# Audio tower with routed experts: expert tiles from two tables, eight of them laid out after five of the eight groups, and a scatter that runs on into the expert phase

## The chip, the cores and the metric

One core of a Trainium2 chip runs the whole kernel in one launch. The metric is the device time of that launch in microseconds (us), lower is better.

## What is computed

The input is 64 sequences of 125 frames with 64 features. A convolution over 5 frames (a product with 320 by 128 weights), ReLU and a batch norm over all 64 x 121 = 7744 tokens give h. Then come two residual blocks:

```
h = batchnorm(relu(window5(x) @ W.T + b))
h = h + attention(layernorm(h))     # 8 heads of 16, rotary q; V serves as keys and values; + its own input
h = h + moe(layernorm(h))           # 4 groups of 4 experts, hidden 512, silu(x @ W1) * (x @ W3) @ W2
```

The routing takes one or two of four groups and, in each, one or two of four experts, so that a token goes to one to four experts. With this input the reference's routing makes 15,014 pairs of a token and an expert. By expert they are 1365, 235, 776, 1376, 213, 503, 522, 511, 2146, 1308, 2008, 1882, 791, 204, 653 and 521, or in tiles of 512 rows 3, 1, 2, 3, 1, 1, 2, 1, 5, 3, 4, 4, 2, 1, 2 and 2: 37 tiles.

## The kernel before

**Head.** The convolution runs in 16 chunks of four sequences: TensorE (PE), ReLU on ScalarE (ACT, L849), statistics on VectorE (DVE, L963). Beside it GpSimd (POOL) splits the fp32 expert weights into a rounded high part and a rest (L588, L590), five of 16 experts ahead of the batch norm and eleven in the attention steps; SyncE (SP) loads raw weights (L459) and stores the halves (L465). POOL also makes the inverse root of the batch norm (L597, L599).

**Attention.** A step n works on sequence n: scores, row minimum (DVE, L1029), exponentials (ACT, L869), transposes, product with V. Around it sequences n+5 to n-8 are in other stages: layer norm 1 of n+4, output projection and layer norm 2 of n-5, the normalised row xn2 of n-6 (DVE, L1051), logits of n-8. Both layer norms of a step get their inverse root from POOL (L607, L609), and DVE waits for it one step later. ACT copies each xn2 row into xn_all (L905). Every engine works through its own instructions in order; semaphores join them.

**Routing.** Eight sequences are a group; group g is routed in steps n = 16 + 8g + v with v from 0 to 7, DVE doing parts 1 to 7 at v = 1 to 7 and part 0 of the next group at v = 7 (closer together in groups 5 and 6, and all at once at v = 0 in group 7, step 72). `counted` sets the step in which PE counts the picks. Then ACT (L911) and DVE (L1197 to L1204) fill a stage buffer with the group's rows and slots, and POOL issues 32 indirect DMAs (L628), each of which writes 121 rows of 592 B to their places in the DRAM buffer `routed`: five in most steps, six, eight and then 32 near the end. There are two stage buffers.

**Tables.** After the last group DVE works out the tiles of every expert (L1215 to L1249): the expert and first row of each tile, and begins_i, which says whether a tile begins another expert than the one before. SP writes padding rows behind each expert's last row (L483).

**Expert phase.** 38 tiles of 512 rows run (37, rounded up to even), four to a round (`tiles`). SP loads a tile's weights (L500, 1.5 MB) and rows (L510), PE transposes the rows (L797), forms gate, up and down products from three fp32r products each (L783 to L785) and transposes back (L813). DVE reads each row's weight and token id (`weights`, L1266 to L1272) and writes four blocks of scaled results (L1282) into a ring of four tiles. POOL adds each block to `out` with an indirect DMA (L652). Three lines set the order there:

```
if since(t, ROWS):                     # weights() on DVE, at chunk 1 of tile t
    dve.wait_ge(added[u % 2], adds_before(t, u) - 16 * SUB)       # the adds of tile t - 4 have landed
pool.wait_ge(added[(u - 1) % 2], adds_before(t - 1, u - 1) + begins)   # add_rows
```

With begins = 64 (a new expert) POOL waits until the adds of the tile before have landed, with 0 it doesn't; tile 1 always waits. L618 is a marker instruction ahead of each group of scatters and each tile's adds.

Of the kernel before, what the change touches and what calls it, by code (L numbers as in the profile page):

```python
# [23 lines left out]
D = 128  # L24
# [38 lines left out]
UNUSED = 2 * PICKED * R * SEQ  # L63
# [4 lines left out]
LOOP_GROUPS = (1, 5)  # L68
STEP_FIRST, STEP_END = -5, BATCH + R + 1
SCATTERS = PICKED * R  # L70
SPLIT_FIRST = 5

LAST, NEXT_TO_LAST, THIRD_LAST = ROUTES - 1, ROUTES - 2, ROUTES - 3
# [19 lines left out]
def parts_of(g, v):  # L95

    if is_group(g, LAST):
        when = {0: (1, 2, 3, 4, 5, 6, 7)}
    elif is_group(g, NEXT_TO_LAST):
        when = {0: (1,), 1: (2, 3, 4), 3: (5, 6, 7)}  # L100
    elif is_group(g, THIRD_LAST):
        when = {1: (1,), 2: (2, 3), 3: (4,), 4: (5, 6), 5: (7,)}
    else:
        when = {i: (i,) for i in range(1, R)}
    parts = [(g, part) for part in when.get(v, ())] if routed_group(g) else []
    return parts + ([(g + 1, FIRST_PART)] if v == R - 1 and routed_group(g + 1) else [])


def counted(g, v):

    at = 2 if is_group(g, NEXT_TO_LAST) else 3 if is_group(g, THIRD_LAST) else 4
    return routed_group(g) and not is_group(g, LAST) and v == at


def staged(g, v):

    for group, at in ((LAST, 0), (NEXT_TO_LAST, 3), (THIRD_LAST, 5)):
        if is_group(g, group) and v == at:
            return [g]
    late = is_group(g, LAST) or is_group(g, NEXT_TO_LAST)  # L120
    return [g - 1] if v == 0 and not late and not is_group(g, THIRD_LAST) and routed_group(g - 1) else []


def staged_in_front(g, v):

    return [g - 1] if v == 0 and is_group(g, THIRD_LAST) else []


def stage_buffer(g):

    return 1 if is_group(g, LAST) or is_group(g, THIRD_LAST) else 0


def scatters_of(g, v):

    def share(group, i, n):
        per = -(-SCATTERS // n)
        first, end = i * per, min((i + 1) * per, SCATTERS)
        return [(group, first, end)] if routed_group(group) and 0 <= first < end else []
    if is_group(g, LAST):  # L140
        return share(g, 0, 1)
    if is_group(g, NEXT_TO_LAST):
        return share(g - 1, v + 1, 5) if v < 4 else share(g, v - 4, 4)
    if is_group(g, THIRD_LAST):
        return share(g - 1, v, 7) if v < 7 else share(g, v - 7, 5)
    return share(g - 1, v - 1, R - 1)


def ds(at, n):
    return bass.ds(at, n)  # L150


def audio_tower(nc, x_t, conv_w, col_params, row_params, rope_tab, attn_w, route_w, expert_w, out):
    routed = nc.dram_tensor("routed", (UNUSED + EXPERTS * CAP + TILE, ROW), F32, kind="Internal").ap()
    halves_w = nc.dram_tensor("halves_w", (EXPERTS, P, 2 * W_COLS), F32, kind="Internal").ap()
    with ExitStack() as ctx:
# [8 lines left out]
        conv_sb_at = -(-nc.sbuf_base // 32) * 32  # L165
# [20 lines left out]
        y_all = conv_in[:, 0:N_TOK]  # L186
        resid_all = sb("resid", [P, BATCH * D])
        resid = resid_all[0:SEQ, :].rearrange("p (b d) -> p b d", d=D)
        xn_all = sb("xn_all", [P, BATCH * D])
# [54 lines left out]
        slots = [sb(f"slots{i}", [SEQ, PICKED * R], U32) for i in range(2)]  # L244
        unused_rows = sb("unused_rows", [SEQ, 2, PICKED * R])
        stages = [sb(f"stage{i}", [SEQ, R, ROW]) for i in range(2)]
        tok_id = sb("tok_id", [SEQ, R])
        pad_rows = sb("pad_rows", [P, SUB, ROW])

        tile_no = sb("tile_no", [P, TABLE])  # L250
# [4 lines left out]
        last_tile = sb("last_tile", [P, EXPERTS])  # L255

        more_tiles_i = sb("more_tiles_i", [P, 4], I32)
        tile_row_i = sb("tile_row_i", [P, TABLE], I32)
        tile_e_i = sb("tile_e_i", [P, TABLE], I32)
        begins_i = nc.alloc_sbuf_tensor_at("begins_i", [P, TABLE], I32, offset=conv_sb_at)  # L260
# [9 lines left out]
        w_raw = nc.alloc_sbuf_tensor_at("w_raw", [P, 2, W_COLS], F32, offset=hid_at)  # L270

# [10 lines left out]
        x_rows = in_place_of("norm", xn_all, ROWS, SUB * ROW).rearrange("p k (s c) -> p k s c", s=SUB)  # L282
# [1066 lines left out]
```

## Time and profile before

| | us |
|---|---|
| median of 3 runs (lowest, highest) | 1032.32 (1031.50, 1032.72) |
| the profiled execution, its own time | 1031.12 |
| its span, first to last instruction | 1029.4 |
| busy in the span: PE, DVE, POOL, ACT | 761.1, 719.5, 681.8, 605.6 |
| first and last row minimum of the attention (steps 0 and 63) | 74.94, 500.63 |
| last inverse root of POOL (step 68) | 550.6 |
| last scatter issued | 637.7 |
| first transpose of the expert phase | 642.3 |

The rows further down are from this one execution. Times count from its first instruction; a busy time says nothing of who waits, so they are to be read together with the idle time that the timelines show in brackets with what ended it.

### The profile page before, as it was taken

What the parts mean: (1) busy time and instruction counts of PE and PEld (TensorE: products, weight loads), DVE (VectorE), ACT (ScalarE), POOL (GpSimd) and SP (SyncE); (2) the same over time, 40 slices, a digit from 0 to 9 for tenths busy, and PEclk for the clock granted to TensorE, in tenths of its full rate; (3) what the DMA queues carried; (4) which work ended last, traced back from release to release, by engine and by line L of the source; (5) the groups of instructions that cost most, each with busy time, mean ns of one, the idle gap of its engine ahead of it and who ended that gap; (6) DMA issues with size and microseconds to landing.
All of it is one profiled execution on the core that took longest, in us unless ns stands there. A gap on an engine that the chain in (4) does not pass through costs nothing.

```text
span 1029.4 us, 18756 instructions
## 1 busy us (share of the span) xinstructions
PE 761.1 (74%) x4740; PEld 568.9 (55%) x4740; DVE 719.5 (70%) x2182; ACT 605.6 (59%) x1576; POOL 681.8 (66%) x703
## 2 busy tenths in 40 slices
PE   6968888787777887867511000999999999999980
PEld 2335555665555665645410000788888788888760
DVE  1258999999797987958654400688887888888851
ACT  1239988798788987867600000666665666666640
POOL 2777555127777676768777776077767867766755
PEclk9979999899899998988855555899999999999985
DMA  9787553302112121212113732688888888888833
GB/s 214 290 306 277 185 192 147 101 2 65 47 49 56 37 61 38 67 37 68 49 48 80 247 109 70 279 247 234 228 221 235 245 233 219 227 242 244 231 40 26
DMA packets 63042, 154.23 MB, mean 150 GB/s; under 512 B 11971, under 2 KB 40636, under 8 KB 55932
## 3 DMA queue, kind: packets, MB, share of 16 engines
q1 hardware_dynamic: 28716, 124.79, 35.1%
q0 software_dynamic: 34256, 28.68, 16.0%
q8 instruction: 22, 0.36, 0.1%
q14 instruction: 48, 0.39, 0.1%
HBM read 90.54 MB, written 62.84 MB: 149 GB/s over the span
## 4 chain that ended last, share of the span: by engine, by line
PE 37%; POOL 27%; DVE 15%; issue 12%; DMA 4%; ACT 3%; SPq 2%; DVEq 1%; POOLq 0%; ACTq 0%
POOL routed L628 21%; PE scores_ps L783 3%; PE scores_ps L785 3%; PE pt_ps L783 3%; PE pt_ps L785 3%; PE scores_ps L784 3%; PE pt_ps L784 3%; DMA w_raw<-expert_w 3%; DVE row_low L1029 3%; DVE xn L1051 2%; POOL rstd L609 2%; PE dve_ps L813 2%; PE o_ps L785 2%; PE o_ps L783 2%; PE o_ps L784 2%
## 5 line engine op out<-in xcount | busy, mean ns | idle before, releaser
L628 POOL DMA_INDIRECT routed<-stage,slots x256 | 269.3, 1052 | 76.2 <-issue 76.2
L652 POOL DMA_INDIRECT out<-resid,out_ids x152 | 247.4, 1627 | 49.2 <-issue 48.9
L930 ACT ACTIVATE hid_hi<-resid 128x512 fp32r<-128x512 f32 x152 | 96.1, 632 | 103.2 <-DVE resid L1293 103.2
L869 ACT ACTIVATE probs<-scores_ps,row_low 121x121 f32<-121x121 f32 x512 | 136.3, 388 | 3.4 <-DVE row_low L1029 3.2
L1293 DVE TENSOR_TENSOR resid<-resid,pt_ps 128x512 f32<-128x512 f32 x152 | 104.3, 686 | 42.0 <-PE pt_ps L785 37.8
L1260 DVE TENSOR_TENSOR hid_lo<-resid,hid_hi 128x512 fp32r<-128x512 f32 x152 | 105.4, 693 | 31.5 <-ACT hid_hi L930 27.5
L949 ACT ACTIVATE resid<-scores_ps 128x512 f32<-128x512 f32 x152 | 90.5, 595 | 36.3 <-PE scores_ps L785 34.9
L898 ACT ACTIVATE v_heads<-act_ps,bv_heads,head_mask 128x121 f32<-128x121 f32 x256 | 99.4, 536 | 0.0
L720 PE MATMUL o_ps<-probs_t,v_tok 121*32 121x121 f32 x1024 | 43.9, 292 | 65.7 <-DVE att L1022 63.9
L797 PE MATMUL act_ps<-ident,xn_all 128*128 128x128 f32 x156 | 24.2, 279 | 79.4 <-DMA xn_all<-routed 79.4
L607 POOL TENSOR_TENSOR var_eps<-mv,eps_t 121x2 f32<-121x2 f32 (+1 forms) x73 | 15.3, 209 | 100.8 <-DVE mv L1016 93.6
L728 PE MATMUL pt_ps<-ident,probs 121*121 121x121 f32 x512 | 81.0, 308 | 0.0
L703 PE MATMUL scores_ps<-v_heads,q_cm 64*121 64x484 f32 x256 | 71.0, 628 | 12.7 <-ACT probs L869 12.1
L1029 DVE TENSOR_REDUCE row_low<-scores_ps 121x8 f32<-121x968 f32 x64 | 74.1, 1158 | 5.7 <-PE scores_ps L703 5.1
L728 PEld LDWEIGHTS pt_ps<-ident,probs 121*121 121x121 f32 x512 | 68.2, 210 | 13.5 <-issue 13.5
L936 ACT ACTIVATE x_hi<-act_ps 128x512 fp32r<-128x512 f32 x39 | 23.1, 593 | 88.3 <-PE act_ps L797 88.3
L783 PE MATMUL scores_ps<-x_hi,w_slot 128*128 128x512 f32 x152 | 66.9, 440 | 7.8 <-issue 6.2
L1255 DVE TENSOR_TENSOR x_lo<-act_ps,x_hi 128x512 fp32r<-128x512 f32 x39 | 26.7, 684 | 65.4 <-ACT x_hi L936 65.4
L877 ACT ACTIVATE probs_t<-pt_ps 121x484 f32<-121x484 f32 x128 | 70.2, 639 | 1.5 <-PE pt_ps L728 1.5
L720 PEld LDWEIGHTS o_ps<-probs_t,v_tok 121*32 121x32 f32 x1024 | 27.0, 115 | 76.9 <-issue 56.9
L618 POOL TENSOR_TENSOR marker<-eps_t 128x1 f32<-128x1 f32 x46 | 15.8, 343 | 80.6 <-DMA out<-resid,out_ids 40.6
L749 PE MATMUL act_ps<-ident,xn 121*128 121x121 f32 x128 | 37.1, 306 | 41.6 <-DVE xn L1051 36.3
(195 smaller groups left out, 2139.1 us busy)
## 6 DMA issues: line engine op xcount, KB each, us to landing
w_slot<-halves_w SPq DMA_DIRECT2D x39, 1536.0 KB, 6.6
halves_w<-w_slot SPq DMA_DIRECT2D x16, 1536.0 KB, 6.0
w_raw<-expert_w SPq DMA_DIRECT2D x16, 768.0 KB, 7.6
xn_all<-routed SPq DMA_DIRECT2D x39, 296.0 KB, 7.0
routed<-pad_rows SPq DMA_DIRECT2D x16, 296.0 KB, 3.5
routed<-stage,slots POOLq DMA_INDIRECT x256, 2.6
out<-resid SPq DMA_DIRECT2D x8, 484.0 KB
conv_in<-x_t SPq DMA_DIRECT2D x7, 500.0 KB, 10.0
```

The costliest lines, as they stand in the source:

```text
L628: pool.indirect_dma_start(out=routed, out_offset=bass.IndirectOffsetOnAxis(ap=slots[k][:, i:i + 1], axis=0), in_=stages[k][:, i % R, :], i ...
L652: pool.indirect_dma_start(out=out, out_offset=bass.IndirectOffsetOnAxis(ap=out_ids[:, u % ROWS, s:s + 1], axis=0), in_=y_rows[:, u % ROWS, ...
L728: mm = pe.transpose(pt_ps[0:SEQ, h // 4, (h % 4) * SEQ:(h % 4 + 1) * SEQ], probs[:, (u - 1) % 2, h, :], ident[0:SEQ, 0:SEQ])
L783: pe.matmul(ps, w_h, x_h, start=start, stop=False)
L784: pe.matmul(ps, w_h, x_l, start=False, stop=False)
L869: ex = nc.scalar.activation(probs[:, u % 2, h, :], scores_ps[0:SEQ, h // 4, (h % 4) * SEQ:(h % 4 + 1) * SEQ], ACT.Exp, bias=row_low[:, u % ...
L898: cp = nc.scalar.activation(v_heads[:, u % 2, h, :], vT_ps, ACT.Identity, bias=bv_heads[:, h:h + 1], scale=head_mask[:, h:h + 1])
L930: nc.scalar.activation(hid_hi[:, c, :], hid[:, c % 2, :], ACT.Copy).then_inc(hid_hi_done, 1)
L949: nc.scalar.activation(silu[:, c % 2, :], gate_ps[c % 2], ACT.Silu).then_inc(silu_done, 1)
L1029: nc.vector.tensor_reduce(row_low[:, p, :].rearrange("p (a h) -> p a h", a=2), scores_ps[0:SEQ, :, 0:4 * SEQ].rearrange("p a (h j) -> p a ...
L1260: nc.vector.tensor_tensor(hid_lo[:, c, :], hid[:, c % 2, :], hid_hi[:, c, :].bitcast(F32), ALU.subtract).then_inc(hid_ready, 1)
L1293: nc.vector.tensor_tensor(hid[:, c % 2, :], silu[:, c % 2, :], up_ps[c % 2], ALU.mult).then_inc(hid_done, 1)
```

## The change

The scatter and the tiles are cut in two. After group 4 (steps 53 to 55) DVE works out a first table of eight whole tiles of the rows of groups 0 to 4; after group 7 a second one of all that is left. With this input the first holds 1, 1, 2, 1, 2 and 1 tiles of experts 0, 3, 8, 9, 10 and 11, and the second 29 tiles over all 16 experts, so that begins_i is set for 21 of the tiles 1 to 36 where it was set for 15. The tables are spread over columns by a small product on PE.

POOL issues three scatters a step from step 21 on (`scatters_by`), 156 until step 72, and the other 100 behind the last step, ahead of its first add. The tile loops of the other engines no longer wait for them; SP waits for groups 0 to 4 ahead of the rows of tiles 0 to 3, and for all (`late`) ahead of tile 8. The weights of tiles 0 to 3 are requested in step 57.

The stage buffers go. Rows lie in one buffer for all 64 sequences: an SP DMA copies each xn2 row there (ACT's copies L905 and L911 go), POOL writes the token ids once, DVE writes routing weights and slots (to_rows) without waiting for a scatter. DVE's xn2 waits for the landing of the row two steps back. Routing parts 1 to 7 sit at v = 0 to 4 in groups 0 to 6.

In the head the input comes in eight parts for four, the first five experts are split by ACT (high part) and DVE (rest) between convolution chunks, and POOL splits one ahead of the batch norm and ten in the steps. SP's and POOL's step loops are unrolled; the other engines' loop covers three groups for four.

```diff
-LOOP_GROUPS = (1, 5)
+EARLY_GROUPS = 5
+EARLY_TILES = 8
+PER_STEP = 3
+LOOP_GROUPS = (1, 4)
+X_PARTS = 8
+SPLIT_CHUNKS = (7, 9, 10, 12, 13)
+BEFORE_BN = SPLIT_FIRST + 1
...
-        when = {i: (i,) for i in range(1, R)}
+        when = {0: (1,), 1: (2,), 2: (3,), 3: (4, 5), 4: (6, 7)}
...
+    return routed_group(g) and not is_group(g, LAST) and v == 3
...
+def scatters_by(n):
+
+    ready = max(n - 5 - ROUTE_BASE + R, 0) // R
+    return min(ready * SCATTERS, max(n - 4 - ROUTE_BASE, 0) * PER_STEP, ROUTES * SCATTERS)
...
+    n = g * R + ROUTE_BASE + v
+    first, end = scatters_by(n - 1), scatters_by(n)
+    return [(i // SCATTERS, i % SCATTERS, i % SCATTERS + 1) for i in range(first, end)]
...
-            with eng.Fori(1, SURE_TILES // ROWS) as i:
+            with eng.Fori(1, EARLY_TILES // ROWS) as i:
                 for u in range(ROWS):
                     tile(i * ROWS + u, u)
-            eng.wait_ge(table_ready, 1)
+            if late is not None:
+                late()
+            eng.wait_ge(table_ready, 2)
+            with eng.Fori(EARLY_TILES // ROWS, SURE_TILES // ROWS) as i:
+                for u in range(ROWS):
+                    tile(i * ROWS + u, u)
...
+            for e in range(SPLIT_FIRST):
+                sp.dma_start(raw_early[:, e, :], expert_w[e, :, :]).then_inc(early_in, 16)
...
+            for e in range(SPLIT_FIRST):
+                sp.wait_ge(early_split, e + 1)
+                sp.dma_start(halves_w[e, :, :], w_early[e % 4][:].rearrange("p h n -> p (h n)").bitcast(F32)).then_inc(early_out[e % 4], 16)
...
+            def step(n, u, g, v):
+                i = n - LN_FIRST
+                if i % 2 == 1 and 0 <= i < 2 * (EXPERTS - BEFORE_BN):
+                    store_halves(BEFORE_BN + i // 2)
+                if ok(n - 6):
+                    b = n - 6
+                    if b == 0:
+                        sp.wait_ge(early_split, SPLIT_FIRST)
+                    sp.wait_ge(xn2_ready, b + 1)
+                    sp.dma_start(rows[:, b, 0:D], xn2[:, b % 2, :]).then_inc(row_landed[b % 2], 16)
+                    if b % R == R - 1:
+                        sp.wait_ge(h1_done, b + 1)
+                        sp.dma_start(out_b[:, b - R + 1:b + 1, :], resid[:, b - R + 1:b + 1, :]).then_inc(resid_out, 16)
...
+                if early_table(g - 1, v, 1):
+                    sp.wait_ge(table_ready, 1)
...
+                    sp.wait_ge(h_ready, BATCH)
+                    for t in range(ROWS):
+                        load_weights(t, t)
+            steps(sp, step, route, unrolled=True)
+
+            sp.wait_ge(scattered[0], 16 * SCATTERS * EARLY_GROUPS + 16)
+            for t in range(ROWS):
+                load_rows(t, t)
+            sp.wait_ge(row_ends_ready, 1)
...
+            def late():
+                sp.wait_ge(pads_in, 16 * EXPERTS)
+                sp.wait_ge(scattered[1], 16 * SCATTERS * (ROUTES - EARLY_GROUPS))
+            tiles(sp, load_tile, lambda t, u: load_tile(t, u % ROWS), late)
...
-            for e in range(SPLIT_FIRST):
+            pool.wait_ge(early_split, SPLIT_FIRST)
+            pool.memset(rows[:, :, ROW_ID + 1:ROW], 0.0).then_inc(rows_link, 1)
+            pool.iota(rows[:, :, ROW_ID], pattern=[[SEQ, BATCH]], base=0, channel_multiplier=1,
+                      allow_small_or_imprecise_dtypes=True).then_inc(rows_link, 1)
+
+            for e in range(SPLIT_FIRST, BEFORE_BN):
                 split(e, 0)
                 split(e, 1)
...
             def route(g, v):
                 for some in scatters_of(g, v):
                     scatter(*some)
-            steps(pool, step, route)
+                    done[0] = some[0] * SCATTERS + some[2]
+            steps(pool, step, route, unrolled=True)
+            for g in range(ROUTES):
+                first = max(done[0] - g * SCATTERS, 0)
+                if first < SCATTERS:
+                    scatter(g, first, SCATTERS)
...
+                if c in SPLIT_CHUNKS:
+                    e = SPLIT_CHUNKS.index(c)
+                    act.wait_ge(early_in, 16 * SPLIT_FIRST)
+                    if e >= 4:
+                        act.wait_ge(early_out[e % 4], 16)
+                    nc.scalar.activation(w_early[e % 4][:, 0, :], raw_early[:, e, :], ACT.Copy).then_inc(early_hi, 1)
...
-                    nc.scalar.activation(xn_all[0:SEQ, ds((n - 6) * D, D)], xn2[:, (u - 6) % 2, :], ACT.Copy).then_inc(row_ready, 1)
...
-                nc.scalar.activation(stages[stage_buffer(b)][:, :, 0:D],
...
+                    dve.wait_ge(early_hi, e + 1)
+                    nc.vector.tensor_tensor(w_early[e % 4][:, 1, :], raw_early[:, e, :], w_early[e % 4][:, 0, :].bitcast(F32),
+                                            ALU.subtract).then_inc(early_split, 1)
...
-                    need(dve, row_ready, n - 8)
+                    if ok(n - 8):
+                        dve.wait_ge(row_landed[u % 2], rows_landed(n - 8, u))
...
+                if early_table(g, v, 5):
+                    early_tiles()
+                if early_table(g, v, 7):
+                    tables_of(1, 0, EARLY_TILES)
...
+            def early_tiles():
+
+                whole_tiles(0)
+                table_step(nc.vector.tensor_tensor_scan(last_tile[:], ones_e[:], n_tiles[:], 0.0, ALU.mult, ALU.add))
+                table_step(nc.vector.tensor_tensor(lead[:], n_tiles[:], last_tile[:], ALU.subtract))
+                table_step(nc.vector.tensor_scalar(lead[:], lead[:], float(EARLY_TILES), 0.0, ALU.add, ALU.max))
+                table_step(nc.vector.tensor_tensor(early_done[:], lead[:], n_tiles[:], ALU.min))
```

## Rows read from the trace of the kernel before

**Rows 1.** Windows over five stretches (busy us per engine, clock, DMA share, GB/s)
```profile
169.06:222.74 53.68, 43.14 (x371) 32.58 (x371) 49.84 (x189) 44.79 (x145) 12.33 (x21) 0.94 0.17 58
222.74:278.14 55.40, 42.29 (x371) 31.14 (x371) 47.44 (x192) 46.76 (x148) 40.17 (x48) 0.96 0.19 50
392.05:452.75 60.70, 43.41 (x371) 32.77 (x371) 47.99 (x196) 47.28 (x147) 42.19 (x51) 0.89 0.19 49
...
550.60:636.66 86.06, 1.82 (x8) 1.46 (x8) 23.49 (x67) 1.86 (x4) 66.73 (x66) 0.50 0.41 127
636.66:1007.30 370.64, 354.56 (x1676) 286.43 (x1676) 286.40 (x606) 221.74 (x382) 245.85 (x183) 0.97 0.79 219
```

**Rows 2.** Timeline of POOL in one attention step (start us, us, instruction, idle before)
```profile
308.99 0.72 POOL L609 TENSOR_TENSOR rstd<-var_eps,minus_half 121x2 f32<-121x2 f32 x1
...
312.63 1.01 POOL L628 DMA_INDIRECT routed<-stage,slots  x1 [0.30 <-issue]
...
316.59 0.78 POOL L609 TENSOR_TENSOR rstd<-var_eps,minus_half 121x2 f32<-121x2 f32 x1
```

**Rows 3.** Windows from one row minimum to the next, four attention steps
```profile
211.04:216.73 5.69, 4.89 (x46) 3.68 (x46) 5.45 (x24) 5.63 (x19) 0.89 (x3) 1.00 0.00 0
228.41:235.21 6.80, 5.17 (x47) 3.73 (x46) 6.48 (x25) 6.80 (x23) 4.85 (x7) 1.00 0.09 22
241.50:249.41 7.91, 5.00 (x46) 3.69 (x46) 7.33 (x31) 5.90 (x19) 6.20 (x7) 1.00 0.18 49
249.41:256.22 6.81, 6.54 (x49) 5.27 (x49) 5.72 (x24) 5.62 (x18) 5.46 (x7) 0.75 0.49 120
```

**Rows 4.** Timeline of ACT in a step without routing work
```profile
216.80 0.42 ACT L905 ACTIVATE xn_all<-xn 121x128 f32<-121x128 f32 x1
217.00 0.59 ACT L857 ACTIVATE h_cm<-conv_in,bn 128x121 f32<-128x121 f32 x1
```

**Rows 5.** Timeline of DVE in the last group's routing, which runs back to back
```profile
562.65 0.17 DVE L1155 TENSOR_TENSOR second_p<-pmax,second_p 121x40 f32<-121x40 f32 x1
...
564.61 0.36 DVE L1078 TENSOR_TENSOR pairs<-o_ps,next_row 121x128 f32<-121x128 f32 x1
...
566.95 0.31 DVE L1197 TENSOR_TENSOR stage<-weigh 121x128 f32<-121x128 f32 x1
```

**Rows 6.** Timeline of POOL ahead of the batch norm
```profile
57.86 1.80 POOL L590 TENSOR_TENSOR w_slot<-w_raw,w_slot 128x768 fp32r<-128x768 f32 x1
59.64 0.24 POOL L597 TENSOR_SCALAR bn<-bn 128x1 f32<-128x1 f32 x1
```

**Rows 7.** Chain of waits: rows behind weights (start us, us, what)
```profile
641.10 0.33 SPq L500
641.62 6.66 DMA xn_all<-routed
```

**Rows 8.** Windows of two us while several tiles' weights come in
```profile
650.00:652.00 2.00, 2.00 (x10) 1.66 (x9) 1.20 (x5) 1.60 (x4) 0.00 (x0) 1.00 1.03 421
```

**Rows 9.** Timeline of PE, first transpose of two tiles that follow each other
```profile
757.51 0.60 PE L797 MATMUL act_ps<-ident,xn_all 128*128 128x128 f32 x4
...
766.68 0.60 PE L797 MATMUL act_ps<-ident,xn_all 128*128 128x128 f32 x4
```

**Rows 10.** Timeline of POOL, marker ahead of a tile's adds
```profile
760.81 0.19 POOL L618 TENSOR_TENSOR marker<-eps_t 128x1 f32<-128x1 f32 x1 [1.82 <-DMA out<-resid,out_ids]
...
770.77 0.20 POOL L618 TENSOR_TENSOR marker<-eps_t 128x1 f32<-128x1 f32 x1 [1.90 <-DMA out<-resid,out_ids]
...
778.54 0.77 POOL L618 TENSOR_TENSOR marker<-eps_t 128x1 f32<-128x1 f32 x1
...
988.42 0.19 POOL L618 TENSOR_TENSOR marker<-eps_t 128x1 f32<-128x1 f32 x1 [6.78 <-issue]
...
1016.10 0.19 POOL L618 TENSOR_TENSOR marker<-eps_t 128x1 f32<-128x1 f32 x1 [1.95 <-DMA out<-resid,out_ids]
```

**Rows 11.** Tile view of routed, the 256 scatters (duration ns min/median/max)
```profile
L628 POOL DMA_INDIRECT routed<-stage,slots x256: 1010/1014/1650, 230.5 to 636.7; - x128
```

More of the change, by code:

```diff
@@ L109, in counted, with early_table @@
 def counted(g, v):
[L111 to L131, printed above, removed]
-def scatters_of(g, v):
[L136 to L146, printed above, removed]
+    return routed_group(g) and not is_group(g, LAST) and v == 3
+def early_table(g, v, at):
+    return is_group(g, EARLY_GROUPS - 1) and v == at
+def scatters_by(n):
+    ready = max(n - 5 - ROUTE_BASE + R, 0) // R
+    return min(ready * SCATTERS, max(n - 4 - ROUTE_BASE, 0) * PER_STEP, ROUTES * SCATTERS)
+def scatters_of(g, v):
+    n = g * R + ROUTE_BASE + v
+    first, end = scatters_by(n - 1), scatters_by(n)
+    return [(i // SCATTERS, i % SCATTERS, i % SCATTERS + 1) for i in range(first, end)]
 def ds(at, n):
@@ L243, in audio_tower @@
         slots_f = sb("slots_f", [SEQ, PICKED * R])
[L244 to L247, printed above, removed]
+        slots = sb("slots", [SEQ, ROUTES, PICKED * R], U32)
+        unused_rows = sb("unused_rows", [SEQ, ROUTES, PICKED * R])
         pad_rows = sb("pad_rows", [P, SUB, ROW])
-        tile_no = sb("tile_no", [P, TABLE])
+        part_no = sb("part_no", [P, 2])
+        ones_f = sb("ones_f", [P, P])
         expert_no = sb("expert_no", [P, EXPERTS])
@@ L314, in audio_tower @@
         conv_w_in, w_in = sem("conv_w_in"), sem("w_in")
[L315 removed]
+        x_in = [sem(f"x_in{i}") for i in range(X_PARTS)]
+        rows_link = sem("rows_link")
+        early_in, early_hi, early_split = sem("early_in"), sem("early_hi"), sem("early_split")
+        early_out = [sem(f"early_out{i}") for i in range(4)]
         consts = sem("consts")
@@ L374, in need_step, with steps @@
             eng.wait_ge(s, n - first + 1)
-        def steps(eng, step, route=None, stage=None):
+        def steps(eng, step, route=None, front=None, unrolled=False):
             def run(n, u, g, v):
-                if stage is not None:
-                    for group in staged_in_front(g, v):
-                        stage(group)
+                if front is not None:
+                    front(g, v)
                 if not isinstance(n, int) or n < BATCH + R:
@@ L438, in adds_before, with stores_of @@
             return (t - u % 2) * (16 * SUB // 2)
+        def stores_of(e, k):
+            return len([i for i in range(SPLIT_FIRST, e) if i % 2 == k])
         block = ctx.enter_context(nc.Block())
@@ L921, in route @@
                     nc.scalar.activation(less[:], less[:], ACT.Exp).then_inc(exps_ready, 1)
-            steps(act, step, route, rows_to_stage)
+            steps(act, step, front=front)
             def hidden_hi(t, c):
@@ L970, in _ @@
             nc.vector.tensor_scalar(bv_heads[:], head_mask[:], bv_c, None, ALU.mult)
+            for k in range(2, 4):
+                dve.wait_ge(early_out[k], 16)
             dve.wait_ge(bn_rstd, 2)
```

330 lines of the change are left out of this document (184 added, 146 removed).

## The prediction, made before the changed kernel ran

> **What bounds the kernel now.** I read the windows over the stretches first [rows 1]. Between steps 24 and 56 the attention takes 230 us for 32 steps, with POOL 72% busy or less, as the gaps between its DMAs don't count; in the 86 us from 550.6 on only POOL works, with 66 instructions; then comes the expert phase with PE 96% busy. The timeline of POOL explains the first figure [rows 2]: the inverse root, five scatters of 1.01 us with 0.31 us between two of them, the next root 7.60 us later. Five scatters cost 6.6 us, so the layer norm's part is 1.0 us. The steps themselves, by the row minima, are shorter where no scatter holds them [rows 3]: 5.69 us with light routing work, 6.3 to 7.9 with heavy work. So POOL sets the pace of a group's tail, and DVE gets its inverse roots late. After step 63 it is bare: 50 us from 500.6 to 550.6 for five more roots. Then 66 scatters follow, one each 1.32 us, to 637.7. The expert phase is bounded by PE at 9.17 us a tile [rows 9], with POOL close behind: from marker to marker a tile takes 9.96 us where it waits for landed adds and 7.77 where it doesn't [rows 10].
>
> So the end is three terms: the last inverse root of POOL (550.6), the scatters behind it, and from the last scatter to the end 391.7 us (637.7 to 1029.4).
>
> **Head.** PE's first chunk waits for 500 KB less; that is 1.2 us at the 421 GB/s of rows 8 and 2.4 at half of it. But POOL is again the last ahead of the batch norm. Before, its split ended at 59.66 and the batch norm started at 59.64 [rows 6]. Now it may only begin when DVE has made the fifth rest, at chunk 13, and then has two fills and one expert to split, two times 2.65 us. I place that end near 59.2: -0.4 us. Bounds: -2.4 (POOL not in the way), +2 (ACT waits for the five raw weights and holds up the ReLU). The ten splits in the steps and their stores keep their rhythm of one expert in two steps.
>
> **Steps 16 to 63.** A group of eight steps, worked out anew. DVE's own work and a part give 6.7 (v0, part 1: 6.80 before, with ACT's stage copy in it), 6.3 (v1, part 2: what lies between the rows that end at 235.21 and begin at 241.50), 7.9 (v2, part 3) [rows 3]. At v3 PE counts, at the lower granted clock (0.75 in the row of 6.81, so mostly 2.4 GHz with a stretch at 1.2), and DVE does parts 4 and 5, 1.96 us back to back [rows 5]: 6.9. At v4 come the read of the counts, parts 6 and 7, 2.34 us [rows 5], and the slots, on a step of 4.7 without any part: 7.3. For 4.7 I take the 5.69 step of rows 3 less part 6 (1.1 us). v5 to v7 are bounded by ACT: 5.69 less the row copy, which holds ACT for 0.20 us (216.80 to 217.00) [rows 4]: 5.5 each. Sum 51.6. POOL with three scatters has 4.0 + 1.0 = 5.0 us a step and binds none. Group 0 took 53.7 [rows 1]: -2.1; with the head and 0.4 of row copies, step 24 starts at 219.8 for 222.7.
>
> Five groups from there are 258; the last steps, where sequences run out, give 0.5 back. The first table is some 17 DVE instructions on 16 columns, each waiting for the one before. The nearest rows are parts of the routing, 0.2 to 0.4 us for wider ones [rows 5]; 0.25 each, the read-back and the row numbers 1.5 more, less the slack of steps bounded by ACT: +5 (bounds 3 and 8).
>
> **The new waits.** DVE's xn2 now waits for a DMA. Its issue is hidden by two steps, 11 us, as long as the SP queue is short. In step 57 SP waits for ACT's last h_cm, in step 58, and then asks for four tiles' weights, 6.3 MB, ahead of rows 52 and 53. The chain shows rows issued right behind 1.5 MB of weights landing after 6.66 us, so behind them [rows 7]. At 421 GB/s [rows 8] 6.3 MB take 15.0 us, with some 3 us of issue and landing 18 to 19, against 17 us until step 60 needs row 52: +2.5. At 6.66 us a tile it would be 27, so +10; the lower end is 0. Step 64 then would start at 219.8 + 258 - 0.5 + 5 + 2.5, about 485.
>
> **Steps 64 to 68.** Four intervals between roots, each the larger of POOL's 5.0 and DVE's 3.1 us of remaining work with its routing part (2.1, 1.6, 3.1, 2.0): 5.2, 5.0, 6.2, 5.1. Last root at 506.5 for 550.6, **-44 us**. Bounds: 495 and 525.
>
> **Scatters.** By step 67 three a step have issued 141. The other 115 cost 1.32 us each, 152, with three markers: from 507.2 to 660.2. Before, 66 took until 637.7. The last scatter is **22.5 us later**.
>
> Some of them move beside the expert phase's DVE work. In the trace all 256 scatters, most of them beside a busy DVE, lie between 1.01 and 1.65 us with a median of 1.01 [rows 11]; I take no more. The Trainium skill (SBUF — State Buffer, "SBUF: two separate sides") says that GpSimd can't write descriptors while DVE holds their shared port pair, and "A bandwidth-pool intuition that's wrong" gives about 3100 ns for a DMA beside such an instruction that takes 620 alone. With 3.1 us for each scatter in the 40 us of the first four tiles the sum would be some 23 us higher; the trace doesn't agree for DVE's instructions in the attention.
>
> **Expert phase.** Tiles 0 to 3 run at about 535 to 575 under the scatters, 37 us of PE that leave the end. At chunk 1 of tile 4 DVE stops: it waits for the adds of tile 0, which POOL begins only after its last scatter. PE idles until about 670. From there POOL has four tiles of adds in arrears. Its pace is now the bound: 22 of 37 intervals wait for landed adds (21 by the table, and the empty 38th tile), 15 do not. From all such intervals of the trace, of which rows 10 show one of each, I take 10.1 and 7.85: 222 + 118 = 340, a mean of 9.2 for PE's 9.17. PE follows at no cost: from the adds of tile t-4 landing to tile t's results are 16 us, less than four intervals. 13.3 us from the last marker to the end (1016.10 to 1029.4) stay [rows 10], and 1 us from the last scatter to the first marker. Last, the ten rounds of the tile loop that do nothing: POOL idled 6.78 us in front of the marker at 988.42, half of it perhaps its own: +5 (0 to 7). Sum 359.5 for 391.7: **-32 us**.
>
> **The sum.** 660.2 + 359.5 = about 1020 of span for 1029.4, -9. The profiled execution's 1031.1 becomes 1022, and since it lies 1.2 us under the median of the runs shown, **1023 us**. The gain of the attention, 44, is taken back by 49 scatters more behind it, 65; what remains is the four tiles that PE does meanwhile, less what six more expert changes cost POOL (6 times 2.25, 14 us).
>
> **Rivals.**
> 1. *The row DMA becomes the wait.* If the queue of SP holds DVE longer (10 us at the four weights, and one or two where halves are stored in steps 7 to 15), nothing else shortens. For: one queue carries all. Against: two steps of cover. The attention gives back 30 for 44: 1037. It ends above the time before once these stalls exceed 11.5 us.
> 2. *POOL's adds are no bound.* If the waits for landed adds shrink (PE's stream is the same, but a backlog might let the markers pass as at 7.77) and the empty rounds are covered, the phase is PE's: tile 4 from 671, 34 tiles of 9.17 and 22 us of tail: 1005 of span, 1008. Against: the interval of 9.96 holds 1.90 us of waiting for landed adds, which a backlog doesn't remove.
> 3. *Step pace unchanged.* If not POOL but the order of DVE and ACT made the long steps, 24 to 63 stay at 278 us, 17 more than my sum: 1040. Against: the steps of 5.69 in rows 3.
> 4. *It doesn't do what it says.* Had groups 0 to 4 fewer than eight whole tiles, the table would be short, but the routing gives nine. That only four of the eight run ahead of the last scatter is in my sum, at 37 us; all eight would be as much again, 986. Against: the ring of four, in the code. I give it nothing.
>
> **Chances.** My case 0.60 (1012 to 1030), rival 2 0.14, rivals 1 and 3 0.20 together, a near balance 0.06. The bounds of head, table, waits and roots give 10 us to either side; the range takes in rivals 2 and 1: 1006 to 1040. A measurement can tell 0.2%, 2 us, from no change: faster 0.73, same 0.06, slower 0.21.
>
> **What would show it.** Row minima of groups 1 to 3 about 51.6 us apart, POOL idle between roots; one DVE wait for a row near step 60 of 2 to 3 us; last root near 506; last scatter near 660; PE idle from about 575 to 670; markers afterwards without a wait for DVE's results, 9.2 us apart in the mean; begins of 10 us. I am wrong if the last scatter lies after 670, or if PE, not POOL, is waited for after it.

## The result and the profile after

The changed kernel takes 1043.8 us (median of 4 runs, 1041.6 to 1045.7), the kernel before, beside it on the same chip, 1031.9 (4 runs, 1031.4 to 1032.7): a ratio of 1.0114, interval 1.0091 to 1.0137. It is slower by 1.1%, where the forecast was 0.9% faster (1023 for the 1032.3 of the runs shown), and lies above the range of 1006 to 1040. The profiled execution took 1044.7 us, with a span of 1042.9. All times below are of profiled executions where they stand beside an event, and medians where a ratio stands beside them. A ratio leaves out a run over 1.5% longer than the fastest of the same kernel, as these may be of a slower state of the chip.

The windows over three groups of attention steps (the prediction wanted 51.6 each), step 60, the stretch from the last inverse root to the first add marker, and the rest:

```profile
core 0: us, PE busy (x) PEld busy (x) DVE busy (x) ACT busy (x) POOL busy (x), PEclk, DMA share, GB/s
218.28:271.99 53.71, 42.26 (x377) 31.54 (x376) 47.72 (x190) 44.98 (x142) 32.52 (x42) 0.97 0.20 54
271.99:327.08 55.09, 43.24 (x371) 32.90 (x371) 47.74 (x190) 43.79 (x137) 32.23 (x41) 0.94 0.19 50
327.08:378.68 51.60, 43.77 (x366) 33.53 (x367) 47.31 (x190) 42.00 (x133) 32.24 (x42) 0.90 0.21 55
464.12:475.54 11.42, 6.79 (x45) 4.82 (x45) 6.38 (x26) 5.18 (x16) 3.86 (x6) 0.70 0.48 182
510.35:667.45 157.10, 50.12 (x221) 39.90 (x221) 50.81 (x140) 29.07 (x50) 119.48 (x119) 0.64 0.45 143
667.45:1042.90 375.45, 320.89 (x1465) 254.97 (x1465) 256.62 (x543) 192.26 (x334) 252.90 (x190) 0.92 0.70 182
```

Only the third group has 51.60; the other two carry 2 and 3.5 us more. The last root is issued at 510.35 (550.6 before), so the attention gave back 40 us. The stretch of scatters behind it lasts 157 us, and the last row of the table is where the forecast goes wrong: 375 us from the first add marker to the end, and 358 were predicted. Three groups of POOL from the page, and one of VectorE:

```profile
L674 POOL DMA_INDIRECT routed<-rows_all,slots x256 | 265.3, 1036 | 77.2 <-issue 77.2
L705 POOL DMA_INDIRECT out<-resid,out_ids x152 | 241.7, 1590 | 46.5 <-issue 45.9
L1384 DVE CAST out_ids<-rows_all 128x4 uint32<-128x4 f32 x38 | 7.7, 202 | 114.3 <-DMA out<-resid,out_ids 114.3
L663 POOL TENSOR_TENSOR marker<-eps_t 128x1 f32<-128x1 f32 x46 | 20.6, 447 | 70.7 <-DMA out<-resid,out_ids 68.3
```

The scatters cost 1.04 us as before, the adds 1.59. New is the last row: the markers, each the first instruction of a tile's adds, waited 68.3 us in 21 places for the adds of the tile ahead to land. In the kernel before 23 such waits came to 40.6 us; one of 1.90 us stands in [rows 10]. The mean went from 1.76 to 3.25 us.

Two markers of the same kernel on POOL's timeline, and SyncE's for the same stretches (start, length of the issue), tell when a wait is long:

```profile
705.48 0.23 POOL L663 TENSOR_TENSOR marker<-eps_t 128x1 f32<-128x1 f32 x1 [1.78 <-DMA out<-resid,out_ids]
...
711.69 1.55 POOL L705 DMA_INDIRECT out<-resid,out_ids  x1 [0.30 <-issue]
718.91 0.55 POOL L663 TENSOR_TENSOR marker<-eps_t 128x1 f32<-128x1 f32 x1 [5.67 <-DMA out<-resid,out_ids]
...
757.24 0.77 POOL L663 TENSOR_TENSOR marker<-eps_t 128x1 f32<-128x1 f32 x1
...
763.72 1.54 POOL L705 DMA_INDIRECT out<-resid,out_ids  x1 [0.30 <-issue]
767.05 0.22 POOL L663 TENSOR_TENSOR marker<-eps_t 128x1 f32<-128x1 f32 x1 [1.79 <-DMA out<-resid,out_ids]
```

```profile
711.20 0.33 SPq L494 DMA_DIRECT2D w_slot<-halves_w  x1
...
757.42 0.33 SPq L494 DMA_DIRECT2D w_slot<-halves_w  x1
```

Four adds of the same size need 5.67 us to land when 1.5 MB of weights were asked for 5.7 us behind their marker (705.48 to 711.20), and 1.79 us when they were asked for 0.2 us behind it (757.24 to 757.42). In the first case the weights travel just when the last add does: a load's median from issue to landing is 6.9 us. In the profiled execution of the kernel before every weight load from the first add on stands at most 0.7 us ahead of a marker, or 0 to 2 us or over 8 us behind it. I put that down to POOL's waiting for PE's results, which would keep it in step with PE; in the changed kernel POOL has four tiles in arrears and a pace of its own, and the distance drifts. What fixes or frees the distance is argued and not tested by itself, and experiment 7 shows it drifting without early tiles too. That the landing wait follows the distance became **theory A**; its rivals are named in the expectations below as theory B.

### The profile page after: what moved, and what is told of

Its sections match the earlier page's. It is cut to its first block and busy times, and to the rows that moved or that the text cites. A ratio compares the mean times of both kernels' runs of the same rounds, so it can differ in the third digit from the quotient of the medians.

```text
span 1042.9 us, 18410 instructions
## 1 busy us (share of the span) xinstructions
PE 771.9 (74%) x4744; PEld 574.5 (55%) x4744; DVE 725.7 (70%) x2203; ACT 590.6 (57%) x1509; POOL 648.4 (62%) x684
## 5 line engine op out<-in xcount | busy, mean ns | idle before, releaser
L674 POOL DMA_INDIRECT routed<-rows_all,slots x256 | 265.3, 1036 | 77.2 <-issue 77.2
L705 POOL DMA_INDIRECT out<-resid,out_ids x152 | 241.7, 1590 | 46.5 <-issue 45.9
L848 PE MATMUL o_ps<-hid_hi,w_slot 128*128 128x512 f32 x76 | 30.7, 405 | 95.0 <-DVE hid_lo L1371 95.0
L1384 DVE CAST out_ids<-rows_all 128x4 uint32<-128x4 f32 x38 | 7.7, 202 | 114.3 <-DMA out<-resid,out_ids 114.3
L778 PE MATMUL o_ps<-probs_t,v_tok 121*32 121x121 f32 x1024 | 41.0, 278 | 51.9 <-DVE att L1087 50.0
L848 PE MATMUL scores_ps<-x_hi,w_slot 128*128 128x512 f32 x152 | 69.0, 454 | 7.7 <-issue 6.1
L848 PEld LDWEIGHTS o_ps<-hid_hi,w_slot 128*128 128x128 f32 x76 | 14.7, 193 | 99.6 <-DVE hid_lo L1371 96.3
L934 ACT ACTIVATE o_sb<-o_ps 128x242 f32<-128x242 f32 x64 | 24.4, 381 | 71.9 <-PE o_ps L778 71.9
L663 POOL TENSOR_TENSOR marker<-eps_t 128x1 f32<-128x1 f32 x46 | 20.6, 447 | 70.7 <-DMA out<-resid,out_ids 68.3
L849 PE MATMUL scores_ps<-x_lo,w_slot 128*128 128x512 f32 x152 | 61.7, 406 | 0.0
```

The source lines that it names most:

```text
L674: pool.indirect_dma_start(out=routed, out_offset=bass.IndirectOffsetOnAxis(ap=slots[:, g, i:i + 1], axis=0), in_=rows[:, g * R + i % R, :] ...
L705: pool.indirect_dma_start(out=out, out_offset=bass.IndirectOffsetOnAxis(ap=out_ids[:, u % ROWS, s:s + 1], axis=0), in_=y_rows[:, u % ROWS, ...
L848: pe.matmul(ps, w_h, x_h, start=start, stop=False)
```

## Experiments: the expert phase

**1. Almost no weights moved.** From tile 8 on a load brings 64 KB, at the same place in the queue; those tiles are computed with weights of earlier ones. (`behind[0]` is set, here and below, when SyncE's program is written past the loads of the early tiles.)

```diff
+                if behind[0]:
+                    sp.dma_start(w_slots[u % SLOTS][:, 0, 0:P].bitcast(F32),
+                                 halves_w[ds(e, 1), :, 0:P].rearrange("e p n -> p (e n)")).then_inc(weights_in[u % SLOTS], 16)
+                    return
```

> From tile 8 on, the load of an expert's weights moves 64 KB of its 1.5 MB, at the same place in SyncE's order and with the same semaphore; the products of those tiles are then taken with weights left over from earlier tiles. The changed kernel spends 375 us from its first add marker (667.45) to its end, where the prediction had 358, and 21 of its markers wait for the landing of the last tile's adds, 68.3 us in all, 1.8 to 6.4 each. Theory A (the burst of a weight load overlaps the landing of the adds, and the distance of the two is no longer fixed once GpSimd is in arrears): all 21 waits fall to about 1.9, 28 us less, down to the next bound, which is TensorE's 9.28 us a tile from its restart at 683 (34 tiles, 315 us, and 13 behind them: 1011). So 1014 to 1022. Theory B (the waits are long because of the arrears themselves, or because the adds' own transfers are slow in this program): the waits stay at 3.3 in the mean and the time at 1040 to 1046.

Measured: 1024.3 us, 0.9901 of before (0.9867 to 0.9936). All landing waits but five are between 1.78 and 1.99, the longest is 2.50, 43.6 us in all for 68.3. The phase from the first marker lasts 357.1 us (window 664.28 to 1021.40), for a predicted 358. The time is 2 us above theory A's range, and far below theory B's: of the 25 us of waiting 18 came out at the end, as the intervals without a landing wait grew from 7.5 to 7.7 us, and POOL waited once more often for a landing (22 times for 21).

**2. The loads paced by the markers.** Nothing is left out; SyncE waits for the marker of tile t-5 ahead of the weights of tile t.

```diff
                 if since(t, SLOTS):
+                    if behind[0]:
+                        sp.wait_ge(marked, t - 5 + ROUTES + 2)
                     sp.wait_ge(down_done, (t - (SLOTS - 1)) * HC)
```

> From tile 8 on, SyncE waits for the marker of tile t-5 (the sign that GpSimd begins its adds) before it issues the weights of tile t; nothing is left out. Theory A: the burst then lies under the four add instructions (6.4 us) and is over before their landing is waited for, so the 21 waits are 1.8 to 2.4 each and the time falls by 20 to 28 us: 1016 to 1024. Theory B: the waits stay, and the later loads can only hold TensorE up: 1042 to 1060.

Measured: 1027.2 us, 0.9939 of before (0.9917 to 0.9962), so faster than before and 17 us under the changed kernel. POOL's and SyncE's timelines in it:

```profile
702.63 0.19 POOL L668 TENSOR_TENSOR marker<-eps_t 128x1 f32<-128x1 f32 x1 [1.93 <-DMA out<-resid,out_ids]
712.04 0.72 POOL L668 TENSOR_TENSOR marker<-eps_t 128x1 f32<-128x1 f32 x1 [1.96 <-DMA out<-resid,out_ids]
720.01 0.76 POOL L668 TENSOR_TENSOR marker<-eps_t 128x1 f32<-128x1 f32 x1
730.53 0.19 POOL L668 TENSOR_TENSOR marker<-eps_t 128x1 f32<-128x1 f32 x1 [2.25 <-DMA out<-resid,out_ids]
```

```profile
703.07 0.33 SPq L498 DMA_DIRECT2D w_slot<-halves_w  x1
713.01 0.33 SPq L498 DMA_DIRECT2D w_slot<-halves_w  x1
720.94 0.33 SPq L498 DMA_DIRECT2D w_slot<-halves_w  x1
```

Each load is now issued 0.3 to 2.0 us behind a marker, and the waits are 2.2 us in the mean. (The longest, 3.36 us ahead of the marker at 684.85, has no weight load near it; the changed kernel has one of 3.35 in the same place, with a load issued only 9.2 us behind its marker. Their cause stays open.) The phase lasts 358.9 us. The time is 3 us above theory A's range, and 15 below theory B's.

**3. The loads put into the landing on purpose.** As 2, with two tiny transfers, one behind the other, between the marker and the load.

```diff
                     sp.wait_ge(down_done, (t - (SLOTS - 1)) * HC)
+                    if behind[0]:
+                        for i in range(2):
+                            sp.dma_start(delay[:], expert_w[0, 0:1, 0:16]).then_inc(delayed, 16)
+                            sp.wait_ge(delayed, (t - EARLY_TILES) * 32 + 16 * (i + 1))
```

> The paced loads, made bad on purpose: behind the marker of tile t-5 SyncE first makes two tiny transfers, one after the other (64 bytes into a tile of its own), and only then issues the weights of tile t, so that each weight load starts some 4 to 6 us behind the marker and its burst runs over the landing of that tile's adds. Nothing else differs from the paced loads (1027, waits of 2.2 in the mean). Theory A: the 21 waits become 4.5 to 6.5 each, 50 to 90 us more in all: 1075 to 1115. Theory B (pacing helped by holding TensorE or the row loads back, not by where the burst falls): waits as in the paced loads, 1025 to 1032.

Measured: 1071.2 us, 1.0382 of before (1.0356 to 1.0408). Its two timelines:

```profile
759.77 1.07 POOL L674 TENSOR_TENSOR marker<-eps_t 128x1 f32<-128x1 f32 x1
...
773.58 0.20 POOL L674 TENSOR_TENSOR marker<-eps_t 128x1 f32<-128x1 f32 x1 [5.40 <-DMA out<-resid,out_ids]
...
785.01 0.29 POOL L674 TENSOR_TENSOR marker<-eps_t 128x1 f32<-128x1 f32 x1 [3.25 <-DMA out<-resid,out_ids]
```

```profile
764.75 0.37 SPq L504 DMA_DIRECT2D w_slot<-halves_w  x1
...
776.32 0.37 SPq L504 DMA_DIRECT2D w_slot<-halves_w  x1
```

The load at 764.75, 5.0 us behind its marker, gives a wait of 5.40; the one at 776.32, 2.7 us behind, gives 3.25. The sum of waits is 93 us for 48, 45 more, and the time 44 more. The direction is theory A's; the 50 to 90 expected were too many, since the delay was often only 2.8 us. All landing waits by the place of the load, counted from the two timelines of each kernel (a load counts for the marker's interval in which it is issued, one less than 1 us ahead of a marker for that marker's):

| kernel | waits | load 2.5 to 8.5 us behind the marker: waits, mean us | otherwise: waits, mean us |
|---|---|---|---|
| before | 23 | 1, 1.93 | 22, 1.76 |
| changed | 21 | 10, 4.48 | 11, 2.13 |
| paced | 22 | none | 22, 2.18 |
| into the landing | 22 | 19, 4.60 | 3, 1.90 |
| 64 KB loads | 22 | 7, 2.03 | 15, 1.96 |
| before, steps written out (experiment 7) | 17 | 7, 4.74 | 10, 2.01 |

The bounds of 2.5 and 8.5 us are chosen after the fact. Near the upper one the place alone does not decide: loads 8.1 us behind their marker go with waits of 1.9 us (before), 2.3 (changed) and 7.8 (experiment 4). The row of the 64 KB loads says that it is the bytes and not the issue of a load that lengthens the wait: in the same places small loads cost nothing. The Trainium skill (DMA: Bandwidth & Descriptors, "Queues, rings and completion order") says that each DMA engine takes turns between the queues that have work for it, a packet of several descriptors at a time. By that rule the adds and a weight load, on two queues, would share the engines packet by packet, and the adds would take longer while the load lasts; these runs agree, but they show only the sum of the wait and no single packet.

**4. No early tiles.** SyncE waits for all scatters ahead of the rows of tile 0.

```diff
             sp.wait_ge(scattered[0], 16 * SCATTERS * EARLY_GROUPS + 16)
+            sp.wait_ge(scattered[1], 16 * SCATTERS * (ROUTES - EARLY_GROUPS))
```

> SyncE waits for all 256 scatters before it loads the rows of tile 0, so no tile runs before the last scatter and GpSimd is never in arrears; tables and order of tiles stay as changed. Theory A: the loads are again at a fixed distance from the adds, and the phase from the last scatter is as long as in the kernel before (391.7 us from 637.7): 667.4 + 391.7 = 1059, so 1055 to 1064. Theory B in its other form (the expert phase of the changed program is slower by 17 us whatever happens ahead of it): 1072 to 1080. If the early tiles brought nothing at all: 1040 to 1047.

Measured: 1072.5 us (1065.6 to 1079.2), 1.038 of before (1.0331 to 1.0429). The early tiles are thus worth 29 us by the medians, 21 by the two profiled spans. (This kernel has 54.5 us of landing waits for the changed kernel's 68.2; with equal waits the two spans would be some 35 us apart, an estimate, for the 37 of the forecast.) The profiled execution lay between the two forms: 397.6 us from its last scatter (666.28) to the end of its span (1063.9), not 391.7 and not 409. The markers say why. Up to 849.99 the loads keep within 0.5 us ahead of a marker and 1.9 behind it, or to 9.0 and more behind, and the landing waits are 0.7 to 2.7 us. Then comes

```profile
849.99 0.24 POOL L664 TENSOR_TENSOR marker<-eps_t 128x1 f32<-128x1 f32 x1 [1.90 <-DMA out<-resid,out_ids]
...
856.45 1.98 POOL L706 DMA_INDIRECT out<-resid,out_ids  x1 [0.30 <-issue]
866.21 0.27 POOL L664 TENSOR_TENSOR marker<-eps_t 128x1 f32<-128x1 f32 x1 [7.79 <-DMA out<-resid,out_ids]
```

```profile
858.05 0.34 SPq L494 DMA_DIRECT2D w_slot<-halves_w  x1
859.40 0.34 SPq L502 DMA_DIRECT2D rows_all<-routed  x1
```

A load is issued 8.1 us behind its marker, before the issue of the last add (1.98 us long, not 1.55) has ended, and the next marker is held for 7.79 us; from there POOL is in arrears and three waits of 3.1 to 4.3 us follow. So the long waits need no early tile. That the one collision made the arrears, and they the later ones, is the order of the trace and not shown by itself. Theory A's number, 1059, was missed since it took the distance to be fixed for good; why the runs spread over 13 us stays open.

## Experiments: the attention and the scatters

**5. Four scatters a step.** `PER_STEP = 4` for 3.

> PER_STEP = 4: GpSimd issues four scatters a step. Behind the last root are then 64 scatters and not 112: 48 x 1.32 = 63 us less there. Theory A: the steps of the attention have room on GpSimd for a fourth scatter of 1.05 us in most steps; the last root comes 0 to 20 us later (taken 10), the last scatter at 614, and the phase from there lasts about 380: 994, range 975 to 1020. Rival: GpSimd already sets the pace of every step, so 45 steps are 1.05 us longer each, 47 us in all: the last scatter at 651 and the end at 1030.

Measured: 0.9538 of before (0.9471 to 0.9606), from three runs of 983.2, 984.0 and 995.6 us. (The profiled execution is a fourth and the longest, 999.4, with it the median is 989.8; its row times are read, its end is not.) The last root is issued at 521.12, 68 scatters are behind it for 115, the last one at 615.30 for 666.41. The last root comes 10.8 us later for 10 expected, 2.4 of them from the head of this execution and 8.3 from the steps, and the 47 scatters fewer give 62 back (47 times 1.32). This is the largest single effect of the study: three a step leaves POOL idle in the steps, where one scatter more cost 0.2 us (8.3 us for 47), and pays 1.32 us for it later, alone on the path.

**6. The loops written out.** Steps 24 to 47 of TensorE, ScalarE and VectorE without a loop.

```diff
-        def steps(eng, step, route=None, front=None, unrolled=False):
+        def steps(eng, step, route=None, front=None, unrolled=True):
```

> The changed kernel with the attention steps of TensorE, ScalarE and VectorE written out and not in a loop (steps 24 to 47); nothing else. The trace of the changed kernel has steps of 8.35 and 8.44 us at 31 and 39, where the loop goes back, with 2.9 us on VectorE that no semaphore ends, against some 6.5 for the others. Theory A (going back to the head of a loop costs each engine a wait for its instructions, and there is nothing left to hide it under): those two steps fall to about 5.5, the last root and everything behind it comes 5 to 6 us earlier: 1038. Theory B (the two steps are long since a routing part of the group ends there): no difference, 1042 to 1046.

Measured: 1033.0 us, 1.0022 of before (0.9989 to 1.0056). A line of step 31 of the changed kernel (263.64 to 271.99), in which VectorE is idle and nothing that the profile shows ends it, and the window of the same step here:

```profile
270.36 0.30 DVE L1053 BATCH_NORM_STATS2 stat<-dve_ps 121x6 f32<-121x128 f32 x1 [2.89 <-issue]
```

```profile
265.58:270.84 5.26, 4.71 (x47) 3.54 (x47) 5.01 (x23) 5.26 (x19) 4.29 (x7) 1.00 0.20 54
```

Steps 31 and 39 fall from 8.35 and 8.44 to 5.26 us each, 6.3 us together. From step 0 to the last root it is 9.2 us less, the rest in small pieces that I can't assign one by one. The time fell by more than the 5 to 6 us expected, but not all of it by the loops: of the 12.9 us between the two profiled spans 6.8 lie ahead of the last root and 5.7 behind the last scatter, where this execution has 58.7 us of landing waits for 68.2. The Trainium skill (Runtime: NRT & Kernel Launch, "Instruction fetch mechanics") says that a taken branch whose target isn't in the engine's window of instructions forces a fetch before execution goes on; the trace agrees, with 2.89 and 3.00 us of idle time that no semaphore ended in the two steps where the loop goes back, none at its exit (step 47, 5.28 us) and none without a loop.

**7. The same in the kernel before**, all four engines.

```diff
-            with eng.Fori(*LOOP_GROUPS) as g:
-                for v in range(R):
-                    run(g * R + (ROUTE_BASE + v), ROUTE_BASE + v, g, v)
+            for n in range(ROUTE_BASE + R * LOOP_GROUPS[0], ROUTE_BASE + R * LOOP_GROUPS[1]):
+                run(n, n, (n - ROUTE_BASE) // R, (n - ROUTE_BASE) % R)
```

> The kernel before with the 32 attention steps of its loop written out on TensorE, ScalarE, VectorE and GpSimd; nothing else. In it the four steps at which the loops go back (31, 39, 47, 55) last 9.6 to 14.5 us, since the copies of rows into the stage stand there. Theory A (the wait of an engine for its instructions at the head of a loop was hidden under that work): 0 to 4 us less than before. Rival (it stood on the path there too, 3 us each): 12 us less, 1019.

Measured: 1029.7 us (ten runs, 1023.6 to 1037.3), 0.9996 of before (0.9966 to 1.0026). In the whole time no difference can be told, which fits theory A. But its reason, that other work hid the wait, is wrong. In step 31 of the kernel before, VectorE stands idle just as in the changed one:

```profile
276.51 0.30 DVE L990 BATCH_NORM_STATS2 stat<-dve_ps 121x6 f32<-121x128 f32 x1 [3.60 <-issue]
```

It does so again in steps 39 and 47 (3.54 and 3.97 us, at 332.84 and 390.41). In the profiled execution with the steps written out these three are gone, and the steps last 7.71, 6.37 and 6.14 us for 10.51, 9.62 and 11.77. Part of that is lost in the steps behind, 9.24, 9.24 and 9.25 us for 7.33, 6.51 and 6.84, as VectorE now waits there for scatters to land (2.15 us at 279.63 and at 389.13). Step 55, which the expectation counts among those that go back, is the loop's exit; it has 14.54 us before and 14.29 here, with 7.99 and 7.71 us of waiting for scatters. The last root comes 8.9 us earlier (541.75 for 550.60), the last scatter 8.8 us (627.89 for 636.66). So at least part of these pauses stood on the path of the kernel before.

The stretch behind the last scatter takes 394.0 us for 392.7, so this execution, the fastest of the ten, keeps 7.5 us of span. Its landing waits are long by the same rule as in the changed kernel, with no early tile (last row of the table above):

```profile
828.69 0.84 POOL L617 TENSOR_TENSOR marker<-eps_t 128x1 f32<-128x1 f32 x1
...
843.60 0.19 POOL L617 TENSOR_TENSOR marker<-eps_t 128x1 f32<-128x1 f32 x1 [6.07 <-DMA out<-resid,out_ids]
```

```profile
835.27 0.34 SPq L499 DMA_DIRECT2D w_slot<-halves_w  x1
```

This is a second kernel in which the wait follows the place of the load, and it says that the fixed distance of the kernel before hung on its timing. Why the other nine runs are up to 14 us longer isn't shown; waits of this kind could do it.

**8. The weights of tiles 0 to 3 behind the steps.**

```diff
                     sp.wait_ge(h_ready, BATCH)
-                    for t in range(ROWS):
-                        load_weights(t, t)
             steps(sp, step, route, unrolled=True)
+            for t in range(ROWS):
+                load_weights(t, t)
```

> The changed kernel with the four weight loads of tiles 0 to 3 issued by SyncE behind the last step, and not at step 57. Theory A (the four loads, 3.9 us each, stand in SyncE's queue ahead of the row copies, and step 60 waits 4.7 us for one): step 60 falls from 11.4 to about 6.5 us, the last root comes 4 to 6 us earlier, the first transposes stay where they are, and the time falls by as much: 1039. Theory B (the long step has another cause, as the early table's operations on VectorE): step 60 stays at 11 us and the time at 1042 to 1046.

Measured: 1038.5 us, 1.0070 of before (1.0042 to 1.0097). The wait of the changed kernel on VectorE, and the window of step 60 without it:

```profile
465.52 0.41 DVE L1111 TENSOR_SCALAR xn<-dve_ps,rstd,shift 121x128 f32<-121x128 f32 x1
470.65 0.35 DVE L1117 TENSOR_SCALAR xn<-resid,rstd,shift 121x128 f32<-121x128 f32 x1 [4.73 <-DMA rows_all<-xn]
```

```profile
463.99:470.60 6.61, 4.78 (x45) 3.57 (x45) 6.30 (x26) 5.07 (x16) 3.86 (x6) 1.00 0.17 44
```

The step loses 4.8 us and the time 4.5 to 5.3 (by ratio and by median), and the first tile starts no later for it.

**9 and 10. Together.** First four a step with paced loads, then with 6 and 8 as well.

> Four scatters a step and the loads behind the marker of tile t-5, together. Four a step alone had its first add marker at 616 and 381 us from there to the end; the paced loads had 359 us from the first marker. If the two add up: 616 + 359 + 2 = 977, so 970 to 982. If not (with the adds begun earlier, TensorE sets the end, as it then restarts at 632 and takes 34 x 9.28 + 13 = 328): not under 962 in any case. Rival: no gain over four a step alone, 985 to 992.

> Four scatters a step, paced loads, the loops written out and the weights behind the steps, together. If each is worth what theory A gives it, this is 10 us under four and paced: 966, range 958 to 975. Rival (the scatters of GpSimd now set the pace of the last steps, so what the other engines gain is not seen): as four and paced, 977.

Measured: 974.1 us, 0.9437 of before (0.9419 to 0.9455), and 964.4 us, 0.9352 (0.9336 to 0.9368). By the ratios four a step is worth 5.8% and pacing 1.8% alone, together 6.8%: they add up within the interval of the first, or nearly so. Loops and weights bring 9.7 us more, for some 14 alone by the ratios. The last root comes 12.5 us earlier (506.79 for 519.30), but behind it POOL pauses for 6.39 us between two scatters, where it paused for 3.21 in experiment 9:

```profile
590.96 1.01 POOL L679 DMA_INDIRECT routed<-rows_all,slots  x1 [6.39 <-issue]
```

The second has, from its last root to its first marker and from there to its end:

```profile
506.79:605.20 98.41, 49.72 (x221) 39.56 (x221) 50.64 (x139) 29.09 (x50) 71.85 (x71) 0.73 0.74 258
605.20:962.80 357.60, 313.98 (x1465) 251.33 (x1465) 257.26 (x543) 193.72 (x334) 256.64 (x190) 0.94 0.72 191
```

Against the changed kernel the first term is 59 us shorter, the second 18, and the last root 3.6 earlier in spite of four scatters a step. It is faster than both kernels, by 6.5% than the one before.

## Why the prediction was wrong

**The term that failed** is the one of the expert phase: 22 intervals of markers at 10.1 us. They came to 11.3, 27 us more (21 of them with a landing wait, 3.25 us in the mean for the 1.90 of the interval it took from [rows 10], and the first). The 15 others took 7.5 for 7.85, 5 less, and the pause of 5 us for empty rounds was not there: together the phase was forecast 17 us too short. The 10.1 was taken from an execution whose weight loads stood clear of the adds' landing, and its 1.9 us of landing was taken over as a property of the adds. The prediction had itself written that the bound would move to POOL, but didn't ask what that does to the distance of loads and adds. Neither of its two signs of being wrong came: the last scatter lay at 666.41, ahead of 670, and POOL, not PE, set the pace. Experiments 1 and 2 give the phase back its 357 and 359 us, the predicted 358; experiment 3 makes it worse by the same means. So the count of the phase and its bound were right, and the landing wait was mis-sized.

Rival 2 had the waits shrink with a backlog; they grew. Rival 1 was right in its place and small in size. The others didn't come.

**The attention** was right in its mechanism and 4 us off: the last root at 510.35 for 506.5, though step 24 came 1.5 us earlier than forecast. Missed were the two loop ends (6.3 us by experiment 6), which had no term at all. They weren't hidden in the trace before, as the 3.60 us line of experiment 7 shows; the prediction built its steps from others and passed over that line. The stall behind the four weight loads was named and priced at 2.5 us between 0 and 10; it is 4.8. The group without a loop's end took the 51.60 us that were summed for it, in part by luck: its steps lie 0.8 us above to 0.6 below their terms and cancel out. (The clock of 0.75 at v3 is half the stretch at each level, 1.2 and 2.4 GHz, and not mostly the higher.) The group with the early table, 378.68 to 435.98, took 57.3, so 5.7 more for 5 predicted.

**The scatters** behind the last root were 115 as counted and cost their 1.32 us: first marker at 667.45 for 661.2, 6 us later, 4 of them from the root. Most of the rest is a pause between two scatters that had no term and that nothing in the profile ends; the traces of experiments 1 to 6, 8 and 9 have one of 3.1 or 3.2 us too:

```profile
653.23 1.01 POOL L674 DMA_INDIRECT routed<-rows_all,slots  x1 [3.21 <-issue]
```

With 17 from the phase behind it that is 23 us, and 1020 + 23 is the measured span of 1043.

**The tiles ahead** ran as described, but from 542 to 591 for 535 to 575. PE is idle from 591 on, and VectorE's cast waits 88.9 us, until 676.85, for the adds of tile 0:

```profile
676.85 0.17 DVE L1384 CAST out_ids<-rows_all 128x4 uint32<-128x4 f32 x1 [88.87 <-DMA out<-resid,out_ids]
```

They were worth 21 to 29 us by experiment 4, some 35 with equal landing waits, for 37 predicted.

Where the expected gain went, then, in the spans of the two profiled executions: the last root comes 40 us earlier (44 predicted), the stretch from there to the last scatter is 69 us longer (87 before, 156 now; 66.6 predicted), and what follows is 15 us shorter (391.7 and 376.5; 32 predicted). Together that is 13.5 us more. The longer landing waits are enough to turn a gain into a loss: with them back at 2.2 us in the mean (experiment 2) the changed kernel is faster than the one before by 0.6%.

## What to carry over

When a change hands the bound to another engine, every wait taken from the old trace must be asked what kept it short: a distance in time between two transfers that no semaphore holds can be lost with it, and one semaphore wait can restore it (17 us here). Count what a paced helper leaves behind the last step, at the price it has alone there (1.32 us a scatter), before choosing its pace. Idle time that nothing in the profile ends (3.60 us in the old trace) is a term of the sum too, in every kernel that keeps its cause. And a whole time that stays the same doesn't show that nothing moved: in experiment 7 only the row times do.

## What was not expected of the hardware

- Four adds of 128 rows mostly land 1.8 to 2.4 us after the last is issued, but 4.5 us in the mean in the changed kernel, and up to 6.4, when 1.5 MB for another tile are asked for 2.5 to 8.5 us behind their marker; 7.8 in one case of experiment 4.
- Going back to the head of a loop of some hundreds of instructions left VectorE idle for 2.9 and 3.0 us in the changed kernel and for 3.5 to 4.0 us in the one before.
- The 37 scatters issued while VectorE worked on tiles 0 to 4 (542 to 591) last 1.03 us in the mean, the 55 behind them without it 1.01, and all 256 together 1.04, so the 3.1 us that the prediction weighed for a scatter beside VectorE was not seen.
- The head, the same instructions in all these kernels but the one of experiment 7, ends at one of two times: the row minimum of step 0 lies at 73.7 to 74.0 in four profiled executions and at 76.1 to 76.6 in six. This wasn't followed up.
